# Ternary feed-forward stages with the groups skewed and rounding kept raised, and zero-padded products in a GQA stage

**Trace summary.** The page is one execution under the profiler, slowest core; times in us unless marked ns, Lnnn a source line. Parts: engine busy times, 40 slices in busy tenths (PEclk is TensorE's granted clock), DMA queues, the critical chain, the costliest instruction groups (busy, mean ns, idle before and its releaser), DMA issues. The chain is left out here.

```text
span 5070.5 us, 73544 instructions
## 1 busy us (share of the span) xinstructions
PE 4081.5 (80%) x24668; PEld 2129.9 (42%) x24668; DVE 2850.2 (56%) x6941; ACT 1777.1 (35%) x2676; POOL 1078.9 (21%) x997
## 2 busy tenths in 40 slices
PE   5677799999976579999788877863577799999962
PEld 2344344444445434444334555441244344444431
DVE  5655665666645556666454443346355665666646
ACT  2254344444431135555422201221153344444420
POOL 5845222222100121111022000000045222122100
PEclk9888899999987769999955876875688799999985
DMA  1000000000000200000000000210000000000000
GB/s 39 1 6 10 14 10 6 6 9 6 3 23 0 20 17 11 11 11 11 20 1 3 0 2 21 53 28 13 9 2 10 14 10 6 6 9 6 3 7 6
DMA packets 112807, 56.24 MB, mean 11 GB/s; under 512 B 102686, under 2 KB 108126, under 8 KB 111582
## 3 DMA queue, kind: packets, MB, share of 16 engines
q1 hardware_dynamic: 112606, 53.59, 4.5%
HBM read 51.06 MB, written 1.98 MB: 10 GB/s over the span
## 5 line engine op out<-in xcount | busy, mean ns | idle before, releaser
L1910 DVE TENSOR_REDUCE L_cross_score_max_parts<-L_cross_scores 128x1 f32<-128x512 f32 (+1 forms) x1344 | 814.4, 651 | 533.1 <-PE L_cross_scores L2056 524.7
L2169 ACT ACTIVATE L_cross_expsT<-L_cross_scoresT 128x800 f32<-128x800 f32 x768 | 608.0, 835 | 719.5 <-PE L_cross_scoresT L2071 719.5
L2071 PE MATMUL L_cross_scoresT<-L_cross_q,L_cross_keys 64*128 64x400 f32 x3072 | 617.2, 511 | 22.0 <-DMA L_cross_q<-L_cross_max_by_tile 22.0
L2080 PE MATMUL L_cross_attended<-L_cross_expsT,L_cross_z 128*64 128x400 f32 x3072 | 605.1, 515 | 0.0
L2426 DVE TENSOR_REDUCE L_cross_score_max_parts<-L_cross_scores 128x1 f32<-128x512 f32 (+1 forms) x672 | 410.1, 652 | 208.1 <-PE L_cross_scores L2528 202.1
L2661 ACT ACTIVATE L_cross_expsT<-L_cross_scoresT 128x800 f32<-128x800 f32 x352 | 275.5, 835 | 280.9 <-PE L_cross_scoresT L2543 280.9
L2056 PE MATMUL L_cross_scores<-L_cross_keys_half,L_cross_q_half 64*128 64x512 f16 (+1 forms) x1344 | 339.4, 379 | 29.9 <-DVE L_cross_score_max_parts L1910 22.7
L2071 PEld LDWEIGHTS L_cross_scoresT<-L_cross_q,L_cross_keys 64*128 64x128 f32 x3072 | 285.4, 190 | 162.6 <-issue 48.7
L2080 PEld LDWEIGHTS L_cross_attended<-L_cross_expsT,L_cross_z 128*64 128x64 f32 x3072 | 187.3, 136 | 227.6 <-issue 186.7
L2056 PEld LDWEIGHTS L_cross_scores<-L_cross_keys_half,L_cross_q_half 64*128 64x128 f16 x1344 | 92.1, 93 | 437.9 <-DVE L_cross_score_max_parts L1910 303.0
L174 POOL TENSOR_TENSOR L_cross_x_norm_rstd<-L_cross_x_norm_var_eps,_cross_x_norm_minus_half 100x1 f32<-100x1 f32 x48 | 26.8, 558 | 903.5 <-DVE L_cross_x_norm_var_eps L147 903.5
(11 more groups left out here) (649 smaller groups left out, 7106.1 us busy)
## 6 DMA issues: line engine op xcount, KB each, us to landing
L_cross_ctx<-ctx_rows SPq DMA_DIRECT2D x48, 352.0 KB
L_cross_ctxT<-ctx_cols SPq DMA_DIRECT2D x32, 361.0 KB, 4.0
weights<-L_self_weights_in SPq DMA_DIRECT2D x2, 1218.0 KB, 6.0
weights<-L_experts_weights_in SPq DMA_DIRECT2D x1, 2306.5 KB, 8.8
weights<-L_cross_weights_in SPq DMA_DIRECT2D x2, 1153.0 KB, 5.1
weights<-L_experts_weights_in SPq DMA_DIRECT2D x1, 2199.0 KB, 8.9
weights<-L_rwkv_weights_in SPq DMA_DIRECT2D x1, 1700.5 KB, 14.2
weights<-L_mlp_weights_in SPq DMA_DIRECT2D x2, 643.5 KB, 4.0
```

Of the source, the lines that this page charges most:

```text
L1910: nc.vector.tensor_reduce(top3[:, at, k:k + 1], s_ps[s][:, 0:width], AX.X, ALU.max).then_inc(s_read.sem, 1)
L2071: last = nc.tensor.matmul(t_ps[n % 2][:, s, 0:GROUP], keys[i][on, c * 128:(c + 1) * 128], q[i][on, f * GROUP:(f + 1) * GROUP], start=True, ...
L2080: last = nc.tensor.matmul(o_ps[64 * s:64 * s + 64, 0:GROUP], z[i][:, c, 0, :], p[n % 4][:, s, :], start=(c == 0), stop=(c == STEPS_UNIT - 1))
L2169: nc.scalar.activation(p[n % 4][:, :, :], t_ps[n % 2][:, :, 0:GROUP], ACT.Exp, scale=scale).then_inc(exp_done.sem, 1)
```

**Timings so far.**

| quantity | value |
|---|---|
| median of three runs | 5066.66 us (5064.14 to 5090.13) |
| the profiled execution: its time, its span | 5072.28 us, 5070.5 us |
| TensorE, VectorE, ScalarE, GpSimd busy, share of the span | 80%, 56%, 35%, 21% |
| gated ternary stage, from 3392 to 3525 us (133 us) | VectorE 89.9, TensorE 42.2, ScalarE 16.1, GpSimd 5.2 us busy; clock 0.55 |
| gelu ternary stage, from 4912 to 5070 us (158 us) | VectorE 109.7, TensorE 32.9, ScalarE 10.1, GpSimd 12.0 us busy; clock 0.52 |
| GQA stage, the part from 2600 to 2700 us | TensorE 91.5, VectorE 53.8, ScalarE 29.2, GpSimd 29.9 us busy; clock 0.52 |

**Reference program.**

```python
def _weight_quant(w):
    scale = 1.0 / jnp.clip(jnp.mean(jnp.abs(w)), 1e-05)
    return jnp.clip(jnp.round(w * scale), -1.0, 1.0) / scale
def _act_quant(x):
    scale = 127.0 / jnp.clip(jnp.max(jnp.abs(x), axis=-1, keepdims=True), 1e-05)
    return jnp.clip(jnp.round(x * scale), -128.0, 127.0) / scale
def _bitlinear(x, w):
    return jnp.einsum('bsi,oi->bso', _act_quant(x), _weight_quant(w))
# gated: L2_ffn
_bitlinear(silu(_bitlinear(x, w_gate)) * _bitlinear(x, w_up), w_down)
# gelu: L3_ffn, where each bitlinear takes rmsnorm(x) first and adds a bias
bitlinear(gelu(bitlinear(x, w1, b1)), w2, b2)
```

**Patch.** Both ternary stages are rewritten with one code. The loops are unrolled and the groups skewed: x and hidden rows have two buffers, and on each engine the down side of group g-1 (turning, copying, down product, adding) lies among the up side of group g. Rounding adds the constant 12582912 and the rows stay raised by it; they are clipped in one operation in place of two, turned by TensorE while raised, and lowered by ScalarE in the copy to bf16. ScalarE also takes the normalisation (scale and bias from GpSimd) and all copies out of PSUM that VectorE had. In the gelu stage the second normalisation of x is folded into the first one's epsilon, the norm of the hidden rows is folded into their quantisation scale, and GpSimd adds the output bias to x ahead. The output is added to x in one operation for each member.

In the GQA stage each product takes all 128 partitions: GpSimd makes a second tile in which the queries of the other three strips are zero (beside the keys tile, which it made before), and the values tile holds each key/value head's 8 columns among 128, the others zero, so that the four products of a member accumulate into one result. The other hunks only rename semaphores, with no other effect on the code of those stages.

The diff, cut to its core. The old code of the ternary stages, which is replaced throughout, is in the listing above.

```diff
         kz = [st.sb(f"keys_apart{b}", [128, WAYS, T]) for b in range(2)]
-        v = [st.sb(f"v{b}", [T, U, KV_HEADS, STRIP]) for b in range(2)]
+        qz = [st.sb(f"queries_apart{b}", [128, KV_HEADS, T]) for b in range(2)]
+        v = [st.sb(f"v{b}", [T, U, KV_HEADS, 128]) for b in range(2)]
...
+            strips = core.constant("head_of_4").unsqueeze(2).to_broadcast([128, KV_HEADS, T])
...
+                    pool.wait_ge(qT_ready.sem, qT_ready.at(M // U))
                     pool.wait_ge(kT_ready.sem, kT_ready.at(M // U))
                 if M >= 2:
                     pool.wait_ge(scores_made.sem, scores_made.at(0, 2 * (M - 2) + 1))
+                every = qT[M // U % 2][:, tokens(M % U)].unsqueeze(1).to_broadcast([128, KV_HEADS, T])
+                nc.gpsimd.tensor_tensor(qz[M % 2][:, :, :], every, strips, ALU.mult)
                 own = kT[M // U % 2][:, tokens(M % U)].unsqueeze(1).to_broadcast([128, WAYS, T])
                 nc.gpsimd.tensor_tensor(kz[M % 2][:, :, :], own, heads, ALU.mult).then_inc(kz_ready.sem, 1)
...
                 for b in range(2):
                     r = 2 * (n % 2) + b
-                    nc.tensor.matmul(s_ps[N % 2][0:T, b, 0:4 * T], qT[g % 2][lane(r), tokens(u)], kz[N // 2 % 2][lane(r), :, :].rearrange("p a t -> p (a t)"),
+                    nc.tensor.matmul(s_ps[N % 2][0:T, b, 0:4 * T], qz[N // 2 % 2][:, r, :], kz[N // 2 % 2][:, :, :].rearrange("p a t -> p (a t)"),
                                      start=True, stop=False)
...
-                    last = nc.tensor.matmul(o_ps[lane(r), 0:4 * T], v[g % 2][:, u, r, :], pT[:, 4 * b:4 * b + 4, :].rearrange("p h t -> p (h t)"), start=True, stop=True)
+                    last = nc.tensor.matmul(o_ps[:, 0:4 * T], v[g % 2][:, u, r, :], pT[:, 4 * b:4 * b + 4, :].rearrange("p h t -> p (h t)"), start=(r == 0), stop=(r == KV_HEADS - 1))
...
-                nc.scalar.copy(v[g % 2][:, :, :, 0:DH8], out_ps[0:T, 0:U * KV_HEADS * DH8].rearrange("p (u r d) -> p u r d", u=U, r=KV_HEADS)).then_inc(v_ready.sem, 1)
+                src = out_ps[0:T, 0:U * KV_HEADS * DH8].rearrange("p (u r d) -> p u r d", u=U, r=KV_HEADS)
+                for r in range(KV_HEADS):
+                    last = nc.scalar.copy(v[g % 2][:, :, r, STRIP * r:STRIP * r + DH8], src[:, :, r, :])
+                last.then_inc(v_ready.sem, 1)
...
+                nc.gpsimd.tensor_tensor(norm.rstd[:, :], norm.var[:, :], norm.half[:, :], ALU.pow)
+                nc.gpsimd.tensor_tensor(minus_mean[:, :], norm.mv[:, :, 0], minus_one[:, :], ALU.mult)
+                pool.drain()
+                nc.gpsimd.tensor_tensor(offset[:, :], minus_mean[:, :], norm.rstd[:, :], ALU.mult).then_inc(norm.rstd_ready.sem, 1)
+            def add_bias(g):
+                pool.wait_ge(xn_ready.sem, xn_ready.at(g))
+                b2 = w("b2").unsqueeze(1).to_broadcast([T, U, C])
+                nc.gpsimd.tensor_tensor(group(X, g), group(X, g), b2, ALU.add).then_inc(bias_added.sem, 1)
...
+                else:
+                    last = nc.vector.tensor_scalar(norm.var[:, :], norm.mv[:, :, 1], 1.0 + RMS_EPS, RMS_EPS * LN_EPS, ALU.mult, ALU.add)
+                last.then_inc(norm.var_ready.sem, 1)
...
+            def raise_weights(mat):
+                nc.vector.tensor_scalar(raised[mat][:, :], w(mat), wscale[:, mats.index(mat):mats.index(mat) + 1], ROUND, ALU.mult, ALU.add)
+                dve.drain()
+                nc.vector.tensor_scalar(raised[mat][:, :], raised[mat][:, :], ROUND + 1.0, ROUND - 1.0, ALU.min, ALU.max).then_inc(raised_ready.sem, 1)
+            def raise_rows(rows, by):
+                for u in range(U):
+                    nc.vector.tensor_scalar(rows[:, u, :], rows[:, u, :], by[:, u:u + 1], ROUND, ALU.mult, ALU.add)
+                dve.drain()
+                return nc.vector.tensor_scalar(rows[:, :, :], rows[:, :, :], ROUND + 127.0, ROUND - 128.0, ALU.min, ALU.max)
+            def steps_of_rows():
+                dve.drain()
+                nc.vector.tensor_scalar(top[:, :], top[:, :], QUANT_EPS, 1.0 / 127.0, ALU.max, ALU.mult)
+                dve.drain()
+                nc.vector.reciprocal(scale[:, :], top[:, :])
+            def quantise_x(g):
+                dve.wait_ge(xn_ready.sem, xn_ready.at(g))
+                rows = xn[g % 2]
+                nc.vector.tensor_reduce(top[:, :], rows[:, :, :], AX.X, ALU.max, apply_absolute_value=True)
+                steps_of_rows()
+                for m in range(M - 1):
+                    nc.vector.tensor_scalar(unscale_x[g % 2][:, m, :], top[:, :], wmean[0:T, m:m + 1], None, ALU.mult)
+                dve.drain()
+                raise_rows(rows, scale).then_inc(xq_ready.sem, 1)
+            def hidden(g, u):
+                if g >= 2 and u == 0:
+                    dve.wait_ge(hT_made.sem, hT_made.at(g - 2, U - 1))
+                dve.wait_ge(up_made.sem, up_made.at(g, u))
+                if gated:
+                    dve.wait_ge(act_done.sem, act_done.at(g, u))
+                    last = nc.vector.scalar_tensor_tensor(h[g % 2][:, u, :], up_bank(1, u)[0:T, :], unscale_x[g % 2][:, 1, u:u + 1], silu[:, u, :], ALU.mult, ALU.mult)
+                else:
+                    last = nc.vector.scalar_tensor_tensor(h[g % 2][:, u, :], up_bank(0, u)[0:T, :], unscale_x[g % 2][:, 0, u:u + 1], w("b1"), ALU.mult, ALU.add)
+                last.then_inc(h_read.sem, 1)
+            def quantise_h(g):
+                rows = h[g % 2]
+                dve.drain()
+                if not gated:
+                    dve.wait_ge(act_done.sem, act_done.at(g, U - 1))
+                    if g >= 1:
+                        dve.wait_ge(norm_h.rstd_ready.sem, norm_h.rstd_ready.at(g - 1))
+                    norm_h.square_statistics(dve, [rows[:, u, :] for u in range(U)], RMS_EPS)
+                nc.vector.tensor_reduce(top[:, :], rows[:, :, :], AX.X, ALU.max, apply_absolute_value=True)
+                if not gated:
+                    dve.drain()
+                    dve.wait_ge(norm_h.rstd_ready.sem, norm_h.rstd_ready.at(g))
+                    nc.vector.tensor_tensor(top[:, :], top[:, :], norm_h.rstd[:, :], ALU.mult)
+                steps_of_rows()
+                nc.vector.tensor_scalar(unscale_h[g % 2][:, :], top[:, :], wmean[0:T, M - 1:M], None, ALU.mult)
+                dve.drain()
+                if not gated:
+                    nc.vector.tensor_tensor(scale[:, :], scale[:, :], norm_h.rstd[:, :], ALU.mult)
+                    dve.drain()
+                raise_rows(rows, scale).then_inc(hq_ready.sem, 1)
+            def add_output(g):
+                dve.wait_ge(down_made.sem, down_made.at(g))
+                if not gated:
+                    dve.wait_ge(bias_added.sem, bias_added.at(g))
+                for u in range(U):
+                    x = member(X, g, u)
+                    last = nc.vector.scalar_tensor_tensor(x, y_ps[0:T, u * C:(u + 1) * C], unscale_h[g % 2][:, u:u + 1], x, ALU.mult, ALU.add)
+                last.then_inc(x_added.sem, 1)
...
+            quantise_x(0)
+            for mat in mats:
+                raise_weights(mat)
+            for g in range(GROUPS):
+                hidden(g, 0)
+                hidden(g, 1)
+                if g + 2 < GROUPS:
+                    statistics(g + 2)
+                hidden(g, 2)
+                hidden(g, 3)
+                if g + 1 < GROUPS:
+                    quantise_x(g + 1)
+                if g >= 1:
+                    add_output(g - 1)
+                quantise_h(g)
+            add_output(GROUPS - 1)
...
+            turn_x(0)
+            for u in range(AHEAD):
+                up(0, u)
+            for g in range(GROUPS):
+                if g >= 1:
+                    turn_h(g - 1, 0)
+                    turn_h(g - 1, 1)
+                for u in range(AHEAD, U):
+                    up(g, u)
+                if g >= 1:
+                    turn_h(g - 1, 2)
+                    turn_h(g - 1, 3)
+                    down(g - 1)
+                if g + 1 < GROUPS:
+                    turn_x(g + 1)
+                    for u in range(AHEAD):
+                        up(g + 1, u)
+            for u in range(U):
+                turn_h(GROUPS - 1, u)
+            down(GROUPS - 1)
...
+            def normalise(g):
+                if g >= 2:
+                    act.wait_ge(xT_made.sem, xT_made.at(g - 2))
+                act.wait_ge(norm.rstd_ready.sem, norm.rstd_ready.at(g))
                 for u in range(U):
+                    last = nc.scalar.activation(xn[g % 2][:, u, :], member(X, g, u), ACT.Identity, scale=norm.rstd[:, u:u + 1], bias=offset[:, u:u + 1])
+                last.then_inc(xn_ready.sem, 1)
+            def lower_weights(m):
+                act.wait_ge(raised_ready.sem, raised_ready.at(0, m))
+                nc.scalar.activation(ternary[mats[m]][:, :], raised[mats[m]][:, :], ACT.Identity, bias=minus_round[:, 0:1]).then_inc(ternary_ready.sem, 1)
+            def lower_x(g):
```

(89 more changed lines are left out.)

128 lines of the change are left out of this document (75 added, 53 removed).

**Outcome.** New time over old: 0.9731, so faster.

| | before | after |
|---|---|---|
| median time | 5067.1 us (5064.14 to 5090.13) | 4935.4 us (4925.72 to 4942.02) |
| ratio after / before | | 0.9731, 95% interval 0.9708 to 0.9754 |
| span of the profiled execution | 5070.5 us | 4940.2 us |
| gated ternary stage | 135.0 us | 80.4 us (-54.6) |
| gelu ternary stage | 158.2 us | 85.8 us (-72.4) |

The account below looks back on a forecast made before the run. The prediction took the ternary stages as bound by one group's serial chain and the GQA stage by TensorE. 5067 - 110 (ternary) - 40 (GQA) = 4917 us; some clock loss made 4925 likeliest, range 4885 to 4985.

Parts of the forecast that it names:

- The step that divided a group into work and waits: Ternary stages: one group's serial chain is the bound; VectorE falls to 16 and 20 us a group, neighbouring group covers waits.
- Its size: Ternary stages: four periods save 4 x 14 and 4 x 18 us, less some 18 for fill and last group: about 110.
- The step on the clock in the GQA stage: GQA stage, TensorE: clock stood at 0.50 under strip products; with padded full-height products it stays up for most of the stage.
- The step that failed: GQA stage: a slot falls from 7.1 to about 5.6 us; less 4 us of memsets and value copies, 40 us saved.
- The strongest way to end slower: Padded GQA stage stays at clock 0.50 (+80 us), ternary gain mostly eaten (-50 us left): 5097 us; chance of slower 0.02.

**Why the prediction held, and where two of its terms did not.**

The prediction was 4925 us (4885 to 4985), faster; measured were 4935.4 us, 0.9731 of the time before. Two terms missed in opposite directions: the ternary stages gave 124 us where 110 were forecast, and the GQA stage 12 us where 40 were. That the two misses partly cancel is luck.

**The main cause.** The two ternary stages took 135.0 and 158.2 us and take 80.4 and 85.8. Less 3 us of statistics that now lie ahead of the marks between which these times are taken, that is 124 us of a change of 130. With the GQA stage of before put back beside them the kernel still ran at 0.9779 of the time before, with both ternary stages unchanged in length.

**The step that divided a group into work and waits** was right. It said that the chain of one group is the bound, that VectorE's work falls to 16 and 20 us a group, and that the neighbouring group covers the waits. Measured from the first hidden row of one group to that of the next, the periods fell from 30.1 and 38.2 us to 14.3 and 17.8. With the same operations and the groups in sequence the stages took 118.0 and 118.1 us, so that with these operations the overlap is worth 37.6 + 32.3 = 70 of the 124 us, and the shorter chain the other 54. The overlap with the old operations wasn't tried. In that sequence VectorE was busy for 41.0 us of the three gated periods in place of 63.0, but they were only 6.5 us shorter (83.9 for 90.4), since the normalisation and the copies now lay on ScalarE in the same chain and VectorE waited for them. In the gelu stage, where a whole normalisation is gone too, the three periods were 25.3 us shorter (89.3 for 114.6). That VectorE's work sets the new period is shown by splitting each clip into two operations again: 1.66 us of added VectorE work lengthened a period by 1.7 us in the gated stage and 1.5 in the gelu stage.

**Its size** was 14 us too small. The forecast took four periods, 14 and 18 us saved in each, less 18 us for the uncovered first and last group. Measured, the three periods between the first and the last group gave 47.4 + 61.3 = 109 us where 3 x 14 + 3 x 18 = 96 had been forecast. What lies ahead of them and behind gave 15, where the fourth periods less 18 made 14. So the mis-sized term was VectorE's work in a group: 16 and 20 us in the sum, about 13 and 16 us busy in the trace. The clearest item is the quantisation of the rows of x, 3.2 us in the sum and 2.0 measured (maximum 0.69, scaling 0.88, clip 0.43).

**The step on the clock in the GQA stage** was right in kind. It read that TensorE stood at 0.50, 1.2 GHz, while products in strips of 32 filled nearly all of its time, and rose to 1.00, 2.4 GHz, behind a 2.87 us run of full-height products. Padded, its mean over the slots went from 0.57 to 0.89. With the scores padded and the values left in strips it was 0.80 and the stage took 263.7 us against 258.1: the values products are cheaper in strips (31 us busy against 53), and with them padded the stage was still shorter. The Trainium skill says in "TensorE: Matmul & The Clock Gate", in "Part 1: The HAM clock gate", that the default state is throttled and activity releases the throttle, with 1.2 and 2.4 GHz as the two states. The traces agree on the two levels. They also show a stage in which the engine was busy for 9.5 of 10 us and stayed at 0.50, so that busy time alone doesn't tell the clock. The same page says in "Part 3: Packing small matmuls" that products at different strips run concurrently. The trace agrees: an instruction of the scores pair took 0.39 us of busy time in strips at a clock near 0.57, and a full-height one of the projections 0.68.

**The step that failed** is the next one: that a slot falls from 7.1 to about 5.6 us throughout. The last pairs of slots do better, 10.1 us in place of 13.4. Together the nineteen gaps away from the starts of groups fell by 22 us (120.2 to 98.4), 1.15 a slot and not 1.5, as one pair in each middle group still takes 12.0 us. But the four slots around each of the three starts of a group took 106 us together before and take 110. And the first slot begins 5.5 us later behind the first statistics (28.1 us, 22.6 before), where the sum had 4. Clearing the four times wider values tiles takes GpSimd 3.6 us where it took 1.0; with the scores alone padded the first slot began at 25.3. All slots together gave 17 us (225.8 to 208.8), the later first slot took 5.5 back, and with 0.5 us at the end 12 remain. The forecast took TensorE for the bound of all slots, since it was busy nearly throughout. At the starts of groups it had been waiting for others already: 11.5 us at the three starts before the scores products, 14.2 now, and 7.1 us for rotated queries and keys from VectorE, 14.6 now. A faster TensorE waits longer there.

**What it waits for before the scores** is the order of GpSimd's work. GpSimd waited for the probabilities of a slot, 9.2 us, and only then set apart the keys that had been ready for 10.2 us, while TensorE stood idle for 4.7 us. Behind that gap its clock was 0.50 for some 3 us. With those two products moved ahead of that wait, and nothing else changed, the GQA stage took 236.6 us in place of 258.1, and the clock over the slots rose to 0.93. Thus about 33 us are there between this and the 270.1 us of before, near the 40 forecast. But the kernel before had the same order and up to 4.3 us of the same wait. What the new order would give with strips wasn't tried, so how much of the 33 is due to the padding is open. The waits for the rotations stayed (13.9 us), and what would end them is open as well: with the projections and rotations of the later groups cut to 8 columns of 400 the stage took 261.7 us, and 275.4 with strips, but the rotations themselves hardly got shorter (1.7 us for 2.1), because their last addition ended only with GpSimd's product beside it.

The strongest way to end slower, the clock at 0.50 under padded products, didn't happen.

**What to carry to other kernels.**

Where a chain crosses engines, look for overlap with its neighbour. In the gated stage here, taking a third of VectorE's work away (63 to 41 us) shortened three periods by only 6.5 us as long as the groups ran in sequence; with the overlap VectorE's own work gave the period to within 10 to 13%. Before the gain of a faster engine is multiplied by the number of slots, look at the lengths of single slots: those that end in a wait for someone else can keep their length, and the fixed order on a helper engine can be the reason. A busy share near 1 at a granted clock of 0.5 is a reason to look at the shape of the products.

**What the runs showed of the hardware.**

- With scores and values in strips of 32, two at a time, TensorE stood at 1.2 GHz through many stretches of 10 us with 9.4 to 10 us busy. With full-height products, three quarters of the rows zero, it was at 2.4 GHz in the last steady slots, where a pair of products cost 1.5 us. A pair in strips took 1.55 to 1.65 us at 1.2 GHz and 0.86 to 0.92 in the short stretches at 2.4 GHz. So padding gains next to nothing on these products; the gain is on the others (turning the probabilities took 44.9 us in the stage before and 30.2 after).
- Cutting 400 columns of projection to 8 made the stages no shorter: 261.7 for 258.1 us padded and 275.4 for 271.4 in strips, at a lower mean clock (0.83 and 0.52 against 0.89 and 0.59), in one execution each.
- An addition on VectorE of two tiles in SBUF ended 0.02 us behind a GpSimd product that had started 0.1 us before it, twelve times of twelve: 1.44 us for 8 columns. With 400 columns it took 1.04 us where such a product ran beside it and 0.57 where none did.
- Stages with the same code differed by up to 14 us between kernels (1378.8 to 1392.9 us for the same stretch of 1.39 ms), so a change of 13 us was certain only in the stages' own times.
